# All heads' features and the mask edges by VectorE, nine denominators by ScalarE, and other loads and stores of x

**Trace summary.** How to read it: one execution, slowest core, us unless ns; L and a number is a source line. 1 busy time by engine, 2 the same in 40 slices (tenths; PEclk the granted TensorE clock), 3 DMA queues, 4 the chain that set the end, 5 groups by cost and what they waited for, 6 DMA issues and landing times.

```text
span 422.7 us, 6746 instructions; the slowest of 8 cores (419.7 to 422.7 us)
## 1 busy us (share of the span) xinstructions
PE 409.8 (97%) x2471; PEld 264.7 (63%) x2471; DVE 369.9 (88%) x628; ACT 317.2 (75%) x500; POOL 66.5 (16%) x79
## 2 busy tenths in 40 slices
PE   6999999999999999999999999999999999999995
PEld 5899874445545444454554545555445579999895
DVE  4899999899989998786997999888999997879793
ACT  2757568699999999989699898998899415446320
POOL 2060660200000230000000200000410002516150
PEclk9999999999999999999999999999999999999999
DMA  5960023062272324306113131530611200000011
GB/s 127 283 228 2 2 40 117 0 99 32 69 128 41 85 38 112 106 2 149 45 57 103 50 99 21 130 100 2 150 50 52 98 2 2 2 2 2 1 51 51
DMA packets 10465, 28.84 MB, mean 68 GB/s; under 512 B 2496, under 2 KB 3264, under 8 KB 10432
## 3 DMA queue, kind: packets, MB, share of 16 engines
q1 hardware_dynamic: 10288, 28.39, 26.2%
q10 hardware_dynamic: 144, 0.01, 0.0%
HBM read 27.15 MB, written 1.25 MB: 67 GB/s over the span
## 4 chain that ended last, share of the span: by engine, by line
PE 65%; DVE 16%; DMA 4%; issue 4%; ACT 1%; SPq 1%; DVEq 0%; ACTq 0%
PE ps L1679 36%; PE ps L1687 13%; DVE tiles L816 6%; PE ps L1808 5%; DMA scale_row<-scales_d 3%; PE ps L1771 3%; DVE work_t L926 2%; PE ps L1792 2%; PE ps L1570 2%; DVE work_t L929 1%; DVE stats L614 1%; PE ps L1546 1%; DMA scales_d<-scale_t 1%; DVE x_all L842 1%; SPq L457 1%
## 5 line engine op out<-in xcount | busy, mean ns | idle before, releaser
L1679 PE MATMUL ps<-tiles,v 128*128 128x512 f32 x512 | 227.4, 595 | 0.0
L816 DVE SCALAR_TENSOR_TENSOR tiles<-r_row,batch_cols,mask_gt 128x1024 f32<-128x1024 f32 x127 | 158.6, 1282 | 17.6 <-PE ps L1679 17.4
L1679 PEld LDWEIGHTS ps<-tiles,v 128*128 128x128 f32 x512 | 94.4, 190 | 107.5 <-issue 104.6
L1687 PE MATMUL ps<-v,tiles 128*128 128x129 f32 x768 | 92.4, 277 | 1.0 <-DVE tiles L816 0.6
L1687 PEld LDWEIGHTS ps<-v,tiles 128*128 128x128 f32 x768 | 88.5, 192 | 2.8 <-issue 2.6
L1359 ACT ACTIVATE sign<-r_row,batch_cols 128x1024 bf16<-128x1024 f32 x72 | 76.4, 1136 | 0.7 <-POOL weight_part L547 0.7
L508 POOL TENSOR_TENSOR rstd<-var_eps,minus_half 128x8 f32<-128x8 f32 x8 | 17.2, 2148 | 188.1 <-DVE var_eps L625 112.7
L1808 PEld LDWEIGHTS ps<-w_heads,work_t 128*128 128x128 f32 x256 | 30.5, 192 | 12.0 <-issue 11.0
L816 DVE SCALAR_TENSOR_TENSOR tiles<-r_row,q,mask_gt 128x1024 f32<-128x1024 f32 x29 | 37.1, 1299 | 0.5
L1808 PE MATMUL ps<-w_heads,work_t 128*128 128x128 f32 x256 | 31.9, 277 | 2.6 <-DVE work_t L929 2.1
L1369 ACT ACTIVATE leaky<-h_t,row_bias 128x1024 f32<-128x1024 f32 x28 | 31.9, 1141 | 0.2
(11 more groups left out here) (185 smaller groups left out, 383.3 us busy)
## 6 DMA issues: line engine op xcount, KB each, us to landing
scale_row<-scales_d SPq DMA_DIRECT2D x16, 512.0 KB, 4.5
r_row<-row_exps_d SPq DMA_DIRECT2D x15, 512.0 KB, 7.3
tiles<-adj_t_in SPq DMA_DIRECT2D x7, 512.0 KB, 13.1
h_t<-row_exps_d SPq DMA_DIRECT2D x7, 512.0 KB, 8.9
scales_d<-scale_t SPq DMA_DIRECT2D x64, 1.0 KB
out<-x_all SPq DMA_DIRECT2D x4, 256.0 KB, 2.1
off<-w_out_in SPq DMA_DIRECT2D x1, 640.0 KB, 12.1
x_all<-x_in SPq DMA_DIRECT2D x2, 256.0 KB, 4.2
```

The costliest lines, as they stand in the source:

```text
L816: nc.vector.scalar_tensor_tensor(tiles[:, k, :], r_row[:, m % ROWS, :], q_j, mask[:, k, :], ALU.max, ALU.mult).then_inc(tile_ready, 1)
L1679: last = nc.tensor.matmul(acc_t(m, half), v[:, m % 2, k, 0:D], tiles[:, k, half * HALF:(half + 1) * HALF], start=(k == 0), stop=(k == T - 1))
L1687: last = nc.tensor.matmul(acc(m, it, 0, V1), tiles[:, k, it * P:(it + 1) * P], v[:, m % 2, k, 0:V1], start=new_bank, stop=(k == T - 1), sk ...
```

**Timings so far.**

| | before |
|---|---|
| device time, median of 3 runs | 424.95 us (424.3 to 425.3) |
| profiled execution, its own time | 424.49 us |
| its span on the slowest core | 422.7 us |
| TensorE busy | 409.8 us (97%) |
| VectorE busy | 369.9 us (88%) |
| ScalarE busy | 317.2 us (75%) |
| ScalarE busy, 80 to 100, 100 to 120, 120 to 140, 140 to 160, 160 to 180 us | 19.86, 19.97, 19.97, 19.93, 19.97 us |
| VectorE busy in the same stretches | 19.65, 18.50, 19.03, 18.31, 16.58 us |
| one sign tile, one leaky row, one row of exponentials on ScalarE | 1.14 us each |

**Computes.**

```python
# layers 0, 2, 3:  attention = softmax(where(adj > 0, leaky(s_i + d_j), -9e15));  out = attention @ Wh
# layer 1, for each of 8 heads:
e = leaky_relu(s1[..., :, None] + s2[..., None, :], 0.2)
e = softmax(e, axis=-1)                      # over all 1024 nodes
att = where(adj > 0, e, -9e15)
out_h = sigmoid(einsum('hbnm,hbmd->hbnd', att, hW))
out = einsum('hbnd,h->bnd', out_h, avg_w[0]) + avg_b[0]
```

**Change tried.** VectorE scales the features of all heads behind the first and makes the edge mask (`not_equal` in place of ScalarE's Square). Heads 6 and 12 become direct, so nine of 16 are. Rows for direct heads get more buffers and are asked for earlier. At the start the second half of x is loaded ahead of weights, ScalarE centres its first half (x and mean enter with the other sign, and the ReLU behind takes scale -1), and the second turn moves ahead of the first values. The last store is in three parts instead of two.

```diff
-DIRECT = tuple(FIRST_HEAD + i for i in (3, 5, 7, 9, 11, 13, 15))
+DIRECT = tuple(FIRST_HEAD + i for i in (3, 5, 6, 7, 9, 11, 12, 13, 15))
-SQUARES_AT = {1: (0, 2), 2: (2, 4), 4: (4, 5), 6: (5, 7), 8: (7, 8)}
+LATE_DEN_ROWS = FIRST_HEAD + 10
+EDGES_AT = 5
+EDGES_IN = {3: (0, 1), 6: (1, 4), 7: (4, 8)}
@@ loads, sync engine
             sp.dma_start(x[:, 0, 0:TH], x_h[0, :, 0:TH]).then_inc(x_in[0], 16)
+            sp.dma_start(x[:, 0, TH:], x_h[0, :, TH:]).then_inc(x_in_rest, 16)
             sp.dma_start(w_out[:, 0], w_out_h[:, 0]).then_inc(w_loaded, 16)
             sp.dma_start(w_wide[:, 0, 0:D], w_in_h[:, 0, :]).then_inc(w_loaded, 16)
-            sp.dma_start(x[:, 0, TH:], x_h[0, :, TH:]).then_inc(x_in_rest, 16)
@@ rows of direct heads
-            return h_t[:, 0 if d in (0, 2) else 1]
+            if DIRECT[d] < LATE_DEN_ROWS:
+                return h_t[:, 0] if d % 2 == 0 else v_raw[:].rearrange("p t d -> p (t d)")
+            return late_row if d % 2 == 0 else h_t[:, 1]
...
-                if m - FIRST_HEAD in DEN_ROW_AFTER:
-                    spread_den_row(DEN_ROW_AFTER[m - FIRST_HEAD])
+                if m in DIRECT[:-2]:
+                    spread_den_row(DIRECT.index(m) + 2)
@@ last store
+            sp.wait_ge(acc_read, 2 * (MAPS - 1) + 1)
+            store(MAPS - 1, 0, TH)
+            sp.wait_ge(early_finished, 1)
+            store(MAPS - 1, TH, EARLY_TARGETS[MAPS - 1])
+            sp.wait_ge(acc_read, 2 * MAPS)
+            store(MAPS - 1, EARLY_TARGETS[MAPS - 1], T)
@@ vector engine
+            def mark_edges(jt):
+                dve.wait_ge(adj_signed, T)
+                nc.vector.tensor_scalar(mask_ne[:, jt, :], mask_ne[:, jt, :], 0.0, None,
+                                        ALU.not_equal).then_inc(ne_made, 1)
...
-                    if k == T - 1 and is_direct(m + 1):
-                        direct_values(m + 1)
+                    if k == T - 1 and m < LAST_HEAD:
+                        head_values(m + 1)
+                    if k == EDGES_AT:
+                        for jt in range(*EDGES_IN.get(m - FIRST_HEAD, (0, 0))):
+                            mark_edges(jt)
@@ scalar engine
+            def first_centre():
+                act.wait_ge(first_moments, 1)
+                for it in range(TH):
+                    nc.scalar.activation(h[:, 0, it, :], x[:, 0, it, :], ACT.Identity, bias=mom[:, 0, it, 0:1],
+                                         scale=-1.0).then_inc(first_centred, 1)
...
-                if m < LAST_HEAD and not is_direct(m + 1):
-                    scale_head_values(m + 1)
...
-                for jt in range(*SQUARES_AT.get(m - FIRST_HEAD, (0, 0))):
-                    square_piece(jt)
@@ tensor engine
+            turn_piece(0, 0, TH)
             pe.wait_ge(wa_copied, 1)
             values_piece(0, 0)
-            turn_piece(0, 0, TH)
             turn_piece(0, 0, 6)
-            keep_warm(5, warm_ps)
```

More of the change, by code:

```diff
@@ L88 @@
 ROWS = 3
-DIRECT = tuple(FIRST_HEAD + i for i in (3, 5, 7, 9, 11, 13, 15))
+DIRECT = tuple(FIRST_HEAD + i for i in (3, 5, 6, 7, 9, 11, 12, 13, 15))
 SIGN_HEADS = HEAD_MAPS - len(DIRECT)
 DEN_BLOCKS = {False: (0, 0, 3), True: (3, 5, T)}
-DEN_ROW_AFTER = {2: 1, 4: 2, 6: 3, 8: 4, 10: 5, 12: 6}
-SQUARES_AT = {1: (0, 2), 2: (2, 4), 4: (4, 5), 6: (5, 7), 8: (7, 8)}
+LATE_DEN_ROWS = FIRST_HEAD + 10
+EDGES_AT = 5
+EDGES_IN = {3: (0, 1), 6: (1, 4), 7: (4, 8)}
 SPREAD_ROWS = (LAST_HEAD + 1,)
@@ L114, in sign_index, with opens_signs @@
     return m - FIRST_HEAD - sum(d < m for d in DIRECT)
+def opens_signs(m):
+    return not is_direct(m) and all(is_direct(e) for e in range(FIRST_HEAD + H * batch_of(m), m))
 def is_head(m):
@@ L152, in pieces_up_to, with centred_up_to @@
     return sum(len(pieces(e)) for e in range(l)) + [p[0] for p in pieces(l)].index(lo) + 1
+def centred_up_to(l, lo):
+    return pieces_up_to(l, lo) - 1
 def pieces_of(l):
@@ L242, in gat_stack @@
         row_bias, den_bias = sb("row_bias", [P, B, T, H]), sb("den_bias", [P, B, T, H])
+        late_row = h_part[:].rearrange("p a t d -> p (a t d)").bitcast(FP32)
         leaky_pair = work[:].rearrange("p t d -> p (t d)"), sb("leaky", [P, N])[:]
@@ L347, in gat_stack @@
         stats_done, moments_done, var_ready, first_moments = sem("stats_done"), sem("moments"), sem("var_ready"), sem("first_moments")
-        centred, h_ready = sem("centred"), sem("h_ready")
+        first_centred, centred, h_ready = sem("first_centred"), sem("centred"), sem("h_ready")
         col_max_ready, drop_ready, args_ready = sem("col_max_rdy"), sem("drop_ready"), sem("args_ready")
-        top_ready, first_value, later_value = sem("top_ready"), sem("first_value"), sem("later_value")
+        top_ready, later_value = sem("top_ready"), sem("later_value")
         v_ready, head_v_ready, tile_ready = sem("v_ready"), sem("head_v_ready"), sem("tile_ready")
@@ L362, in gat_stack @@
         den_args, leaky_made, direct_den = sem("den_args"), sem("leaky_made"), sem("direct_den")
-        den_row_in, direct_v_ready = [sem(f"den_row_in{i}") for i in range(2)], sem("direct_v_ready")
+        den_row_in = [sem(f"den_row_in{i}") for i in range(2)]
         head_den, head_recip = sem("head_den"), sem("head_recip")
-        last_x_done = sem("last_x_done")
+        last_x_done, early_finished = sem("last_x_done"), sem("early_finished")
         ht_ready, v_copied, mean_ready = sem("ht_ready"), sem("v_copied"), sem("mean_ready")
@@ L445, in spread_den_row @@
                 b, hd = batch_of(DIRECT[d]), head_of(DIRECT[d])
-                if d < 2:
-                    sp.wait_ge(cols_done, d + 1)
-                else:
-                    sp.wait_ge(direct_den, T * (d - 1 if d in (2, 3) else d))
+                if d == 0:
+                    sp.wait_ge(cols_done, 1)
+                elif d == 1:
+                    sp.wait_ge(mean_done, 2)
+                    sp.wait_ge(v_ready, 1)
+                else:
+                    sp.wait_ge(direct_den, T * (d - 1))
+                if DIRECT[d] >= LATE_DEN_ROWS:
+                    sp.wait_ge(off_done, 2 * B)
+                    sp.wait_ge(cols_done, B)
                 sp.dma_start(den_row(d), row_exps_d[b, 1, hd:hd + 1].to_broadcast([P, N])).then_inc(den_row_in[d % 2], 16)
@@ L479, in _ @@
             spread_den_row(0)
+            spread_den_row(1)
             for m in range(FIRST_HEAD, LAST_HEAD + 1):
@@ L487, in _, with store @@
                     spread_row(m + 3)
-                if m - FIRST_HEAD in DEN_ROW_AFTER:
-                    spread_den_row(DEN_ROW_AFTER[m - FIRST_HEAD])
-            for m in (MAPS - 2, MAPS - 1):
+                if m in DIRECT[:-2]:
+                    spread_den_row(DIRECT.index(m) + 2)
+            def store(m, lo, hi):
                 b = batch_of(m)
[L492 to L497, removed]
+                sp.dma_start(out_h[b, :, lo:hi], x[:, b, lo:hi]).then_inc(out_done, 16)
+            for half in range(2):
+                sp.wait_ge(acc_read, 2 * (MAPS - 2) + half + 1)
+                store(MAPS - 2, TH * half, TH * half + TH)
+            sp.wait_ge(acc_read, 2 * (MAPS - 1) + 1)
[4 more added lines that the diff above has]
+            store(MAPS - 1, EARLY_TARGETS[MAPS - 1], T)
+            sp.wait_ge(out_done, 16 * (2 * B + 1))
         @block.gpsimd
@@ L633, in first_norm @@
                 last.then_inc(first_moments, 1)
-                dve.wait_ge(first_moments, 1)
-                nc.vector.tensor_tensor(h[:, 0, 0:TH], x[:, 0, 0:TH], mom[:, 0, 0:TH, 0:1].to_broadcast([P, TH, D]),
-                                        ALU.subtract).then_inc(centred, 1)
                 row_stats(0, 0, 1)
@@ L644, in first_norm @@
                 for lo, hi in pieces(0)[1:]:
-                    nc.vector.tensor_tensor(h[:, 0, lo:hi], x[:, 0, lo:hi], mom[:, 0, lo:hi, 0:1].to_broadcast([P, hi - lo, D]),
+                    nc.vector.tensor_tensor(h[:, 0, lo:hi], mom[:, 0, lo:hi, 0:1].to_broadcast([P, hi - lo, D]), x[:, 0, lo:hi],
                                             ALU.subtract).then_inc(centred, 1)
@@ L684, in half_norm @@
                 if layer == 2:
-                    dve.wait_ge(head_v_ready, sign_index(FIRST_HEAD + H * (b + 1)))
+                    dve.wait_ge(head_v_ready, H * (b + 1))
                 nc.vector.tensor_tensor(h[:, b, ts], x[:, b, ts], mom[:, l, ts, 0:1].to_broadcast([P, TH, D]),
@@ L751, in scale_values @@
                 if m == 1:
-                    dve.wait_ge(later_value, T - 2)
+                    dve.wait_ge(later_value, T)
                 nc.vector.tensor_tensor(factor[:], v[:, par, :, D], rstd[:, l], ALU.mult).then_inc(factor_ready, 1)
+                if m == 0:
+                    return
                 dve.wait_ge(factor_ready, n + 1)
                 dve.wait_ge(v_copied, n + 1)
-                if m == 0:
-                    first_map_value(0)
-                    return
```

(48 more changed lines are left out.)

**Predicted.** The prediction took TensorE to bound the kernel in the head maps. Sign sums -1.9 us, late denominators -1.5 us, end -0.3 us and start -0.3 us made -4 us together, or 421.0 us, range 417.5 to 425.0 us.

**Effect.** Run time went up by 1.2%.

The changed kernel takes 430.09 us (median of 5 runs, 429.82 to 430.93) against 424.9 us for the kernel before on the same chip: 1.0123 times the time before, 95% interval 1.0103 to 1.0144. It is 5.2 us slower. One run each of two of the kernels under Experiments, 483.07 and 472.97 us, fell into a slower state in which the cores of one die show a granted clock of 0.85 to 0.88; it counts in the median given for its kernel, and not in the ratio and its interval.

A forecast was written before the change was run, and what follows sets the result against it.

The forecast's parts named there:

- the balance of ScalarE: Whole kernel: ScalarE loses 19.4 us of features and 8.1 us of edge tiles, gains 18.2 us, ending 9.3 us lighter.
- relief in heads 1 to 4: Early head maps: ScalarE's lost work there was to come before the load of direct head 6.
- VectorE as the way to the slow side: Early heads: VectorE's added 4 to 6 us delay tiles and scaling, about 427 us; slower by over 0.2%: chance 0.12.
- most of this fits: VectorE's added 9.7 us of features and under 8.1 us of edges mostly fit its 17.4 us of waiting for TensorE.
- Edge tiles: Eight edge tiles moved to VectorE, at most as dear as on ScalarE, so under 8.1 us.
- Sign sums, -1.9 us: Head maps: two sign sums of 0.97 us each leave TensorE's chain, -1.9 us.
- Late denominators, -1.5 us: Around heads 3 and 4: late denominators cost TensorE some 3 us of waiting, of which 1.5 us was expected back.
- The end, -0.3 us: Last store, 2.1 us for 256 KB: half as much left at the end, about -0.3 us.
- the start, -0.3 us: Kernel start: -0.3 us, as mask loads fill the DMA engines until about 28 us whoever centres x.

**Why the prediction was wrong.**

**The main cause.** The forecast was 421.0 us with a chance of 0.78 of faster; the kernel took 430.09 us, 5.2 us slower than before. Making head 12 direct put 16 operations of ScalarE (1.14 us each) where eight signs and a 2.4 us scaling had been, ahead of ScalarE's copy of layer 2's values, for which TensorE must wait. Between them stand the first rows of head 13, whose input row also landed 2.5 us after ScalarE was ready for it: the change had moved the request for this row from 263.07 us to 277.02 us. The copy started at 291.35 us in place of 283.72 us, TensorE waited for it 4.55 us, and its granted clock fell to 0.50, which cost another 3.1 us (3.78 for 1.95 us, 8.26 for 7.03 us). With that copy moved ahead of the next head's rows, and nothing else altered, the kernel took 423.83 us; with head 12 alone put back to signs, 422.2 us. With only the row asked for early again, at 262.30 us, the wait was 1.9 us and the kernel took 425.28 us. The kernel before took 424.01 us beside these three.

**The step that failed** is the balance of ScalarE: 27.5 us out, 18.2 us in, "9.3 us lighter", and relief in heads 1 to 4 ahead of the load of head 6. It put the wait for ScalarE behind head 12's block, and the clock behind that wait, at nothing. ScalarE's busy time did fall, from 317.2 to 311.4 us. That is 5.8 us and not 9.3, as the balance left out the read of each sum (0.19 us, 16 more of them) and the centring that moved to ScalarE. But the totals say nothing of head 12, the other head that got 16 operations. The relief of the early heads did not carry over to it: ScalarE came to its work at 262.08 us in place of 262.95 us, 0.9 us earlier, and left it 5.1 us later. The question was what stands next in ScalarE's order behind each new block, and who waits for it.

**VectorE as the way to the slow side.** The prediction named VectorE's added 4 to 6 us between 60 and 160 us as the strongest danger, at 427 us. VectorE did get 3.6 us more there (94.1 to 97.8 us busy). The kernel became slower, but by another engine, so that this warning pointed the right way is luck. With heads 6 and 12 back to signs but all VectorE work kept, the kernel took 424.04 us, the time of before. What VectorE's load did cost is one wait of 1.25 us in the early heads, on every core: the first projection began at 95.40 us in place of 94.02 us. The forecast's "most of this fits" held, with less to spare than it looks: with head 12 as a sign head VectorE of the slowest core waited only 7.0 us for TensorE to free tiles, where it was 17.4 us before. Edge tiles were bounded at 8.1 us and took 8 x 0.419 = 3.4 us (2.9 us by busy time). The Trainium skill, in "VectorE: DVE Perf Modes", section "The perf-mode tier table", puts a bf16 `tensor_scalar` from SBUF in the mode of four elements per cycle; the trace agrees, with 0.42 us for 1024 elements a partition, where VectorE's fp32 `tensor_tensor` of as many elements took 1.22 us.

**Sign sums, -1.9 us.** The two left TensorE as said (0.98 us each). Head 12's bought only the half microsecond by which TensorE came earlier to its wait. Head 6's came through: from the projection at about 163 us to the one at about 202 us it was 39.1 to 39.2 us on the eight cores before and 38.0 to 38.3 us after. With head 6 also back to signs the kernel takes 424.04 us and not 422.2 us; of these 1.8 us the 1.2 us just told are placed, and where the rest comes from isn't shown.

**Late denominators, -1.5 us.** Nothing that can be told from noise came back there: the projection at 162.84 us before was at 163.93 us after, 1.1 us late where it had been 1.4 us late at the first projection. The term was too large from the start: on the slowest core before, TensorE waited 1.5 us for scaled sums between 120 and 180 us, not 3 us, and on the slowest core after it was 1.5 us again. Relief of ScalarE in heads 1 to 4 did not move it. The chain there runs over VectorE's tiles and scaling and the scale row's DMA of 3 to 6 us in both kernels.

**The end, -0.3 us, and the start, -0.3 us.** The end was right: from the start of the last two tiles of x to the end of the span the median of the eight cores is 2.8 us in place of 3.1. On the two slowest cores it is 2.8 us in place of 4.1, but 4.1 us is one core's long end. The start gave nothing that can be seen: the second map's first tile was at 35.27 us after and 35.02 us before.

**The sum as the traces of the two slowest cores have it**: +1.1 us by 163 us, back to about 0 by 203 us with head 6's sign sum, +7.1 us at 304 us, unchanged to the last products at 412 and 419 us, -1.3 us at the end, of which about 1 us is the one long end of before. That is the 5.8 us between the two spans.

**What to carry to other kernels.**

When work is moved between engines, don't stop at the sums of busy time. An engine works in program order, so for each place where it gets a longer block, list what stands right behind the block and who waits for it: a copy of 0.8 us that TensorE needs should be issued ahead of bulk work with slack. Ask likewise when the input of that bulk work is requested, as a request behind a late wait on the queue makes the engine idle and everything behind it later. And price a stall of TensorE above its length, since the clock can fall after it.

**What the runs showed of the hardware.**

The clock was the surprise. At the end of TensorE's wait of 4.55 us the granted clock of that core went to 0.50, the level of 1.2 GHz, for about 6 to 7 us and then to 1.00 (2.4 GHz) again; the loss of 3.1 us is two thirds of the wait itself. The loss did not go by the length of the wait: in the same execution the cores waited 3.3 to 5.6 us, and of the two that waited 5.59 and 5.61 us one had a clock of 0.91 from 280 to 300 us and the other 0.83. The Trainium skill, "TensorE: Matmul & The Clock Gate", Part 1, tells of a half-rate state that idleness brings on and activity lifts; the trace agrees, 0.50 and back. With head 13's row asked for earlier, the wait was only 1.94 us, and still the clock from 280 to 300 us was 0.91 on five of eight cores, while it stayed at 1.00 on core 4, which had the same wait to 0.01 us. The loss after a short stall was all or nothing, 1.8 us on each of the five. On one of them the clock fell only after TensorE had resumed at 289.94 us: it was 1.00 from 288 to 290 us, 0.84 from 290 to 292 us with TensorE busy all the while, and 0.50 from 292 to 294 us.

With the last store halved, from 256 to 128 KB, the end behind the last two tiles was about 0.3 us shorter in the median of the cores, 2.8 in place of 3.1 us; no run changed the store alone. The slowest core alone shows 1.3 us, because before the change one core of eight had an end of 4.1 us and the others 3.0 to 3.3 us.
